# Sampling stage: the second half of each strip is summed by TensorE, with new orders for ScalarE and TensorE

## The edit

VectorE's last two passes of the lower half (adding the vertical part, and scaling and adding the base) are taken away. In their place TensorE sums, with two diagonal matrices (1 + scale and scale / 2) that ScalarE makes anew for the image, the rows of x, the vertical part and VectorE's last product into the two PSUM banks of the lower half's horizontal offset; ScalarE evicts the sum with the bias. In the upper half GpSimd's addition and ScalarE's scaled copy of dy are gone, and VectorE adds the vertical part itself. The base is copied for the upper half alone. Tanh and the offset matmuls are done by half and axis, in a new order that runs ahead into the next strip, with one counter (dve_done) of VectorE's steps.

```diff
-                    sp.wait_ge(off_done, n * 2 + 2)
+                    sp.wait_ge(off_done, n * 4 + X1)
                     load_h(b, g0 + k * GS, k)
-                    sp.wait_ge(x_free, n + 1)
-                    sp.wait_ge(base_ready, n + 1)
+                    sp.wait_ge(acc_done, n + 2)
                     load_x(b, g0 + k * GS, k)
-                    sp.wait_ge(unit_done, n * 2 + 4)
+                    sp.wait_ge(evicted, n + 2)
                     store(n, k % 2)
...
                     pool.wait_ge(x_loaded[k], (m + 1) * 48)
-                    pool.wait_ge(unit_done, n * 2)
-                    pool.wait_ge(joined, n + 1)
+                    pool.wait_ge(dve_done, n * 4 + (SEED - 8 + SLOPE1))
                     nc.gpsimd.tensor_tensor(dy[e][:, :, :], x1[k][:, :, :], x0[k][:, :, :], ALU.subtract) \
...
-
-                    pool.wait_ge(diff_ready, n + 1)
-                    pool.wait_ge(vert_ready, n + 1)
-                    pool.wait_ge(base_ready, n + 1)
-                    upper = base[e][:, 0:HG, :].rearrange("p g w -> p (g w)")
-                    nc.gpsimd.tensor_tensor(upper, upper, vert[0][:, :], ALU.add).then_inc(joined, 1)
...
+            def tanh(n, half, axis, turn, by=1):
+                act.wait_ge(off_done, n * 4 + turn)
+                flat = ps[:, half, axis, :, :].rearrange("p j n -> p (j n)")
+                nc.scalar.activation(flat, flat, ACT.Tanh).then_inc(th_ready, by)
...
-                nc.scalar.activation(base[k % 2][:, :, :], x0[k][:, :, :], ACT.Identity,
+                nc.scalar.activation(base[k % 2][:, :], x0[k][:, 0:HG, :].rearrange("p g w -> p (g w)"), ACT.Identity,
                                      bias=keep["bias"][:, bass.ds(b, 1)],
                                      scale=one_scale[:, bass.ds(b, 1)]).then_inc(base_ready, 1)
...
-            def scale_rows(b, n, k):
-                act.wait_ge(rows_done, n + 1)
+            def evict(b, n, k, turns):
+                act.wait_ge(acc_done, n + 2)
+                act.wait_ge(stored[k % 2], turns * 16 + 1)
                 act.sem_inc(act_passed, 1)
-                nc.scalar.activation(scaled[k % 2][:, :], dy[k % 2][:, 0:HG, :].rearrange("p g w -> p (g w)"), ACT.Identity,
-                                     scale=half_scale[:, bass.ds(b, 1)]).then_inc(scaled_ready, 1)
+                nc.scalar.activation(res[k % 2][:, HG:GS, :].rearrange("p g w -> p (g w)"),
+                                     ps[:, 1, 1, :, :].rearrange("p j n -> p (j n)"), ACT.Identity,
+                                     bias=keep["bias"][:, bass.ds(b, 1)], scale=1.0).then_inc(evicted, 1)
+
+            def diagonals(b):
+                for diag, scale in ((half_diag, half_scale), (one_diag, one_scale)):
+                    nc.scalar.activation(diag[:, :], eye[:, :], ACT.Identity, scale=scale[:, bass.ds(b, 1)]) \
+                        .then_inc(diag_ready, 1)
...
+            def strip(n, b, after, turns, k, loads):
+
+                last = after is None
+                k1, k2 = (k + 1) % LB, (k + 2) % LB
+                if not last:
+                    tanh(n + 1, 0, 0, Y0)
+                tanh(n, 1, 1, X1, 2 if last else 1)
+                if not last:
+                    tanh(n + 1, 0, 1, X0)
+                    tanh(n + 1, 1, 0, Y1)
+                if loads[1] is not None:
+                    gelu(loads[1], k2)
+                if not last:
+                    act.wait_ge(dve_done, n * 4 + (SEED - 4 + END0))
+                    copy_base(after, n + 1, loads[0], k1)
+                evict(b, n, k, turns)
+                if not last and k1 == 0:
+                    diagonals(after)
...
+            def gather(n, k):
+                acc = lambda j: ps[:, 1, 1, j, :]
+                pe.wait_ge(dve_done, dve_at(n, END1))
+                for j in range(2):
+                    nc.tensor.matmul(acc(j), one_diag[:, :],
+                                     x0[k][:, HG + 2 * j:HG + 2 * j + 2, :].rearrange("p g w -> p (g w)"),
+                                     start=True, stop=False)
+                for part in (vert[1], slope[1]):
+                    for j in range(2):
+                        ins = nc.tensor.matmul(acc(j), half_diag[:, :], part[:, j * 512:(j + 1) * 512],
+                                               start=False, stop=part is slope[1])
+                ins.then_inc(acc_done, 1)
+
+            def strip(n, k, last):
+
+                k1 = (k + 1) % LB
+                if not last:
+                    pe.wait_ge(gelu_done, n + 2)
+                    pe.wait_ge(dve_done, dve_at(n, SLOPE0))
+                    offsets(k1, 0, 0)
+                pe.wait_ge(evicted, n + 1)
+                offsets(k, 1, 1, 2 if last else 1)
+                if not last:
+                    pe.wait_ge(dve_done, dve_at(n, END0))
+                    offsets(k1, 0, 1)
+                    pe.wait_ge(dve_done, dve_at(n, SLOPE1))
+                    offsets(k1, 1, 0)
+                gather(n, k)
...
+            with pe.Fori(0, BODIES - 1) as m:
+                pe.wait_ge(diag_ready, m * 2 + 2)
                 for k in range(LB):
...
+                    strip(m * LB + k, k, False)
...
+            def slopes(n, e, half, step):
 
                 ty, tx = views(half)
+                nc.vector.scalar_tensor_tensor(vert[half][:, :], ty, 1.0, part(dy, e, half), ALU.add, ALU.mult)
                 nc.vector.scalar_tensor_tensor(ty, ty, 1.0, part(dxy, e, half), ALU.add, ALU.mult).then_inc(dve_step, 1)
                 dve.wait_ge(dve_step, n * STEPS + (step + 1))
                 nc.vector.scalar_tensor_tensor(slope[half][:, :], ty, 0.5, part(dx, e, half), ALU.mult, ALU.add) \
-                    .then_inc(dve_step, 1)
...
-                    dve.wait_ge(th_ready, n * 2 + 1)
-                    dve.wait_ge(scaled_ready, n + 1)
+                    dve.wait_ge(diff_ready, n + 1)
+                    dve.wait_ge(th_ready, n * 4 + Y0)
+                    slopes(n, e, 0, 0)
+                    dve.wait_ge(th_ready, n * 4 + X0)
+                    dve.wait_ge(dve_done, dve_at(n, SLOPE0))
                     ty, tx = views(0)
-                    nc.vector.scalar_tensor_tensor(vert[0][:, :], ty, 1.0, scaled[e][:, :], ALU.add, ALU.mult) \
-                        .then_inc(vert_ready, 1)
-                    dve.wait_ge(diff_ready, n + 1)
-                    dve.wait_ge(vert_ready, n + 1)
-                    corner(n, e, 0, 0)
-                    dve.wait_ge(joined, n + 2)
+                    nc.vector.scalar_tensor_tensor(tx, tx, 1.0, slope[0][:, :], ALU.add, ALU.mult).then_inc(dve_step, 1)
+                    dve.wait_ge(dve_step, n * STEPS + 2)
+                    nc.vector.tensor_tensor(tx, tx, vert[0][:, :], ALU.add).then_inc(dve_step, 1)
+                    dve.wait_ge(base_ready, n + 1)
                     dve.wait_ge(stored[e], (m * 2 + k // 2) * 16 + 1)
-                    leave(b, e, 0)
-
-                    dve.wait_ge(th_ready, n * 2 + 2)
+                    dve.wait_ge(dve_step, n * STEPS + 3)
+                    nc.vector.scalar_tensor_tensor(part(res, e, 0), tx, half_scale[:, bass.ds(b, 1)], base[e][:, :],
+                                                   ALU.mult, ALU.add).then_inc(dve_done, 1)
+
+                    dve.wait_ge(th_ready, n * 4 + Y1)
+                    dve.wait_ge(acc_done, n + 1)
+                    slopes(n, e, 1, 3)
+                    dve.wait_ge(dve_done, dve_at(n, SLOPE1))
+                    dve.wait_ge(th_ready, n * 4 + X1)
                     ty, tx = views(1)
-                    nc.vector.scalar_tensor_tensor(vert[1][:, :], ty, 1.0, part(dy, e, 1), ALU.add, ALU.mult)
-                    corner(n, e, 1, 3)
-                    nc.vector.tensor_tensor(tx, tx, vert[1][:, :], ALU.add).then_inc(dve_step, 1)
-                    dve.wait_ge(dve_step, n * STEPS + STEPS)
-                    leave(b, e, 1)
+                    nc.vector.scalar_tensor_tensor(slope[1][:, :], tx, 1.0, slope[1][:, :], ALU.add, ALU.mult) \
+                        .then_inc(dve_done, 1)
```

More of the change, by code:

```diff
@@ L1152, in sample_phase @@
         hb = [sb(f"h{k}", [P, GS * W]) for k in range(LB)]
-        base = [sb(f"base{k}", [P, GS, W]) for k in range(2)]
+        base = [sb(f"base{k}", [P, HG * W]) for k in range(2)]
         dy = [sb(f"dy{k}", [P, GS, W]) for k in range(2)]
@@ L1156, in sample_phase @@
         dxy = [sb(f"dxy{k}", [P, GS, W]) for k in range(2)]
-        scaled = [sb(f"scaled{k}", [P, HG * W]) for k in range(2)]
+        eye = sb("eye", [P, P])
+        half_diag, one_diag = sb("half_diag", [P, P]), sb("one_diag", [P, P])
         vert = [sb(f"vert{k}", [P, HG * W]) for k in range(2)]
@@ L1168, in sample_phase @@
         x_loaded = [sem(f"x_loaded{k}") for k in range(LB)]
[L1169 to L1174, removed]
+        act_passed = sem("act_passed")
+        gelu_done, rows_done, diff_ready, base_ready, dve_step = (
```

(88 more changed lines are left out.)

## The computation

```python
h = jax.lax.conv_general_dilated(out, dw_w, ..., feature_group_count=C) + dw_b[None, :, None, None]
...
h = jax.nn.gelu(h * bn_g[None, :, None, None] + bn_b[None, :, None, None], approximate=False)
offset = jnp.einsum('oc,bchw->bohw', off_w[:, :, 0, 0], h)          # two offsets, y and x
offset = jnp.tanh(offset) * rng[None, :, None, None] * OFFSET_RANGE_FACTOR
pos = jnp.transpose(offset, (0, 2, 3, 1)) + ref[None]
return _grid_sample_bilinear(x, pos[..., ::-1])                     # x: group-normalised input
...
x = x + _L3_conv_ref(_gn(x), ...)
```

## The kernel as it stood

| | |
|---|---|
| time, median of 3 runs | 10724.68 us (10723.66 to 10724.88) |
| profiled execution, its own time | 10741.83 us |
| its span | 10740.0 us |
| busy over the span: TensorE, VectorE, ScalarE, GpSimd | 9153.7, 8840.9, 7365.0, 5080.1 us |
| matmuls of the sampling stage (line L1312, x2048) | 1229.3 us busy, 745.2 us idle before them |

### Profiler output for the unedited kernel

The page is one execution under the profiler, slowest core; times in us unless marked ns, Lnnn a source line. Parts: engine busy times, 40 slices in busy tenths (PEclk is TensorE's granted clock), DMA queues, the critical chain, the costliest instruction groups (busy, mean ns, idle before and its releaser), DMA issues. The chain is left out here.

```text
span 10740.0 us, 141906 instructions
## 1 busy us (share of the span) xinstructions
PE 9153.7 (85%) x47174; PEld 3972.1 (37%) x47174; DVE 8840.9 (82%) x8924; ACT 7365.0 (69%) x5265; POOL 5080.1 (47%) x1623
## 2 busy tenths in 40 slices
PE   0399997999899999999999999997699976666665
PEld 0133333555444444444444444442344432222222
DVE  8777777999768888888888888887677778888888
ACT  0377776999767777777777777775477765555555
POOL 2377775555422222222222222221355569999998
PEclk6699998999999999999999999998899997777777
DMA  9666665999826666666666666666888887777776
GB/s 365 240 228 228 228 229 191 297 297 293 230 79 194 204 212 210 206 213 209 206 214 207 206 216 206 206 217 208 242 254 255 254 269 272 274 273 274 273 272 228
DMA packets 780656, 2518.27 MB, mean 234 GB/s; under 512 B 68160, under 2 KB 464832, under 8 KB 596160
## 3 DMA queue, kind: packets, MB, share of 16 engines
q1 hardware_dynamic: 780608, 2517.68, 72.2%
HBM read 1575.79 MB, written 941.62 MB: 234 GB/s over the span
## 5 line engine op out<-in xcount | busy, mean ns | idle before, releaser
L1583 PE MATMUL ft_psb<-col_m,ft_zh 128*128 128x512 f16 x8192 | 2436.9, 379 | 0.0
L981 PE MATMUL l_ps<-l_up,l_w_hi 128*64 128x512 f16 x6144 | 1879.2, 381 | 172.3 <-DVE l_down L1084 94.7
L1641 POOL CAST ft_xh<-ft_raw 128x2048 f16<-128x2048 f32 x128 | 241.9, 1890 | 3470.7 <-DVE ft_raw L1738 3470.7
L981 PE MATMUL l_ps<-l_down,l_w_hi 128*64 128x512 f16 x6144 | 1882.1, 381 | 0.0
L1312 PE MATMUL sp_ps<-sp_h,sp_woff 128*128 128x512 f32 x2048 | 1229.3, 755 | 745.2 <-DVE sp_res L1368 737.4
L943 POOL TENSOR_TENSOR l_up<-l_exact,l_up 128x2304 f16<-128x2304 f32 x256 | 1137.2, 4442 | 1079.1 <-DVE l_down L1084 823.8
L1583 PE MATMUL ft_psb<-col_m,ft_zl 128*128 128x512 f16 x4096 | 1552.4, 379 | 0.0
L635 PE MATMUL l_ps<-l_pad,l_wt 128*64 128x512 f32 x6144 | 1320.7, 593 | 37.7 <-POOL l_pad L536 37.7
L1572 PE MATMUL ft_psa<-row_m,ft_xh 128*128 128x512 f16 x4096 | 1224.8, 381 | 48.4 <-DVE ft_zl L1732 31.0
L1732 DVE SCALAR_TENSOR_TENSOR ft_zl<-ft_psa,ft_zh 128x1024 f16<-128x1024 f32 x512 | 624.3, 1219 | 688.7 <-ACT ft_zh L1653 688.7
L981 PE MATMUL l_ps<-l_down,l_w_lo 128*64 128x512 f16 x3072 | 1168.0, 380 | 0.0
(11 more groups left out here) (287 smaller groups left out, 19779.7 us busy)
## 6 DMA issues: line engine op xcount, KB each, us to landing
x_dram<-l_res SPq DMA_DIRECT2D x256, 1024.0 KB, 4.7
ft_pair<-both_dram SPq DMA_DIRECT2D x256, 1024.0 KB, 7.8
l_raw<-x_dram SPq DMA_DIRECT2D x224, 864.0 KB, 8.3
l_raw<-in_xr SPq DMA_DIRECT2D x128, 1280.0 KB, 7.1
xs_raw<-in_xr SPq DMA_DIRECT2D x128, 1024.0 KB, 4.6
ft_raw<-x_dram SPq DMA_DIRECT2D x512, 256.0 KB, 8.1
both_dram<-ft_mg SPq DMA_DIRECT2D x512, 256.0 KB, 7.1
both_dram<-ft_an SPq DMA_DIRECT2D x512, 256.0 KB, 3.4
```

Source lines behind the costliest of these rows:

```text
L981: ins = nc.tensor.matmul(ps[half * HALF:(half + 1) * HALF, h, j, :], wts[:, half, kx, :], two[:, :, kx:kx + W], start=(kx == 0 and wts is ...
L1583: ins = nc.tensor.matmul(ps_b[:, i % 2, pc, :], z[i][:, wc, im * W + pc * P:im * W + (pc + 1) * P], col_m[:, half, wc, 1 - im:3 - im, :].r ...
```

## A guess before measuring

VectorE was taken to bound the sampling stage: ten passes, 12.4 us, plus 0.4 us for collisions make 12.8 us a strip, 2.5 us saved on 128 strips, about 10405 us; predicted 10410 us, 10350 to 10540 in 8 cases of 10.

## On the chip

Run time went down by 2.9%.

The kernel took 10415.94 us, the median of 4 runs (10405.36 to 10419.24), against 10724.17 us before, the median of 4 (10722.07 to 10724.88): a ratio of 0.9707, 95% interval 0.9695 to 0.9719, 308 us less. The profiled execution took 10419.24 us and has a span of 10417.5 us. The two spans differ by 322 us, because the profiled execution of before lies 18 us above its median.

A forecast was written before the change was run, and what follows sets the result against it.

The forecast's parts named there:

- Ten passes at 1.24 us are 12.4 us a strip: VectorE in the sampling stage: one pass of eleven goes, six plus four are left, 12.4 us a strip against 13.6.
- The order hides the wait of 1.3 us for tanh: VectorE's wait for tanh, about 1.3 us a strip: hidden by splitting tanh and running offsets ahead into the next strip.
- 0.4 us for the collisions of four close limits: Whole strip: four limits between 11.3 and 12.4 us lie close together; 0.4 us allowed for collisions, giving 12.8 us.
- TensorE's work of 6.5 us a strip at the quick spacing: TensorE: fourteen matmuls a strip for eight, 6.5 us at the quick spacing, 11.3 us at the slow one.
- The transfers alone need an estimated 11.9 us a strip: DMA engines: 4.17 MB per strip took 77.4% of them, so transfers alone would need an estimated 11.9 us.
- The rival, a ring of 16 us a strip: VectorE's last product, gather, eviction, offsets, tanh: about 16 us a strip, kernel 10815 us; chance of slower 0.05.

## Looking back

### Why the prediction was right

**The main cause.** VectorE's passes and its waits made up a strip before, and its passes set the pace after; the change took one of its eleven passes away and hid its wait for tanh. A strip went from 15.3 to 12.77 us. VectorE's busy time in it fell by 1.4 us (87.5% of 15.3 us, then 93.6% of 12.77), of which 1.28 is the pass taken away, and its idle time by 1.1 us (1.9, then 0.8): 1.35 us of waiting for tanh went, 0.43 us of a new wait came, and a small wait inside the upper half shrank by 0.2 us. Over 128 strips the 2.5 us are about 324 us; the two profiled executions differ by 322 us and the medians by 308 us, a ratio of 0.9707. Neither half of the change does it: with the new orders alone, and twelve passes, the kernel took 10687.6 us, 41 us less than the kernel before measured beside it (10728.58 us); with the sum on TensorE under the old orders it took 11320.96 us, 592 us more. The sum takes two VectorE passes away but puts sum, eviction, offsets and tanh in one ring with VectorE's four passes of the lower half; only the order that runs ahead gives VectorE something else to do meanwhile.

**Ten passes at 1.24 us are 12.4 us a strip: right.** With TensorE's wait for the diagonal matrices moved to the sum, the one place that needs them, a strip took 12.38 us, and VectorE was busy 96.5% of the time. On that kernel two things were left out in turn. Without the rows of x in the sum TensorE's busy time fell from 99% to 87%, and the time stayed (ratio to before 0.9661 against 0.9666). With one more VectorE pass left out it fell, to 10338.93 us, a ratio of 0.9638. GpSimd, the third engine that was almost always busy (97%), waited for VectorE 0.40 us a strip, and VectorE not for it.

**The order hides the wait of 1.3 us for tanh: right.** It fell from 1.35 us in each strip to 3.4 us in 1000 with the new orders alone (VectorE finishing the lower half itself), although the granted clock of TensorE was still 0.80 there: the running ahead hid it, not quicker matmuls.

**0.4 us for the collisions of four close limits (VectorE, GpSimd, TensorE and the transfers): right in size by luck, wrong in kind.** The strip lost 0.43 us beside VectorE's own passes, but to one wait: at the head of every fourth strip TensorE waited about 2.1 us for the diagonal matrices before offset matmuls that do not need them. With that wait moved to the sum, which does need them, the kernel took 10373.66 us, 42 us less, and the loss was gone although the limits stood as close together as before.

**TensorE's work of 6.5 us a strip at the quick spacing: wrong by a factor of almost two, and the weak step.** The forecast took the groups of eight records in the timeline for the eight matmul statements of a strip. The page had 2048 records for 128 strips, 16 a strip, two for each float32 matmul. The fourteen statements of the new strip are 28 records of 0.43 us, 12.0 us at the higher clock level (2.4 GHz, granted clock 1.00), and TensorE is 96% busy. The Trainium skill (FP8 and Floating Point Precision, TensorE Precision Notes) says that true float32 goes through the array in four passes; the trace agrees, with two records of 0.43 us for one matmul of 512 columns, where the Trainium skill (TensorE: Matmul & The Clock Gate, "Wait — 56ns, not 53.3ns?") gives 215.7 ns between back-to-back bf16 matmuls of that width at 2.4 GHz, an estimated 0.86 us for four. The mistake did no harm because 12.0 is still below 12.4, and that was luck: the forecast never saw how close it came. It hid a risk, too: towards the lower level, 1.2 GHz, eight such records took 6.46 us before, 0.81 each, and 28 of them would be an estimated 22.6 us a strip. The granted clock stayed at 1.00 with TensorE idle for 2.1 us at most. With the sum under the old orders TensorE was idle for 3.4 us before a sum, the granted clock was 0.50 over the first four records after that, which took twice the time of the last four, and the sum lasted 8.5 us where 5.2 were expected.

**The transfers alone need an estimated 11.9 us a strip: it fits, but is not shown to be the next limit.** With one VectorE pass less, the strips stopped at 12.13 us, with the DMA engines 99.6% busy (345 GB/s) and VectorE waiting 1.19 us a strip for the store. TensorE (28 records, 12.0 us) and GpSimd (98.5% busy) stand as close, and the store landed 10.0 us after its issue there, hardly later than the 9.8 us in the kernel with the sum under the old orders, whose DMA engines were 60% busy. The Trainium skill (Perfetto Trace Analysis, Engine Utilization) puts a core's share of the memory bandwidth at 358 GB/s when both cores of a pair use it, an estimated 11.7 us for the 4.19 MB of a strip, and lets a core that runs alone go up to about 435 GB/s; the trace reached 345, below both, with its DMA engines 99.6% busy.

**The rival, a ring of 16 us a strip (VectorE's last product, TensorE's sum, ScalarE's eviction, the next offsets, their tanh, VectorE again): it did not come true in this kernel,** but it exists. With the orders of before it turned in 20.0 us. In the new order its links end before VectorE needs them (with TensorE's wait moved, no wait for ScalarE is left in VectorE's list), except where the wait for the diagonals lengthened them.

### What to carry to other kernels

Handing passes from the limiting engine to an idle one paid here only where the receiving engine's answer is needed late: before moving work, draw the ring that it closes, and give the limiting engine another half of the tile to work on while the ring turns. Count an engine's records per unit of work from the page's totals (records divided by strips) before costing new instructions from a group in the timeline. And put a wait at the instruction that needs it, not at the head of the loop: here that was worth 42 us of 10416.

### What the runs showed of the hardware that was not expected

A float32 matmul of 512 columns shows as two records and takes 0.86 us at a granted clock of 1.00. TensorE at 99% of busy time was not the limit: with a seventh of its records left out the time was the same, and its weight loads had shown the wait for VectorE (0.93 us a strip) that the busy share of the matmuls did not. With one VectorE pass less the DMA engines, busy 99.6% of the time, moved 345 GB/s, three bytes loaded for each one stored. A store of 1 MB landed 9.9 us after its issue in the changed kernel (4.5 us before), and as late, 9.8 us, with the sum under the old orders, where the DMA engines were only 60% busy. In both the store is issued right behind the three loads of x (the sum releases the loads, its eviction the store), which would explain it; no run issues it elsewhere.
